# First attention: the preparation steps of the next sequence are placed in other quads

**Profiler page.** How to read it: one execution, slowest core, us unless ns; L and a number is a source line. 1 busy time by engine, 2 the same in 40 slices (tenths; PEclk the granted TensorE clock), 3 DMA queues, 4 the chain that set the end, 5 groups by cost and what they waited for, 6 DMA issues and landing times. The chain is left out here.

```text
span 2190.4 us, 44750 instructions
## 1 busy us (share of the span) xinstructions
PE 1638.2 (75%) x11768; PEld 1212.6 (55%) x11768; DVE 1709.4 (78%) x4420; ACT 1397.8 (64%) x4344; POOL 1183.9 (54%) x1560
## 2 busy tenths in 40 slices
PE   3888888854888888896888888793956666666466
PEld 2666666631556566583566656583635455454355
DVE  4887777766888888645888888656779999999744
ACT  2998788873666677643667767635865555555445
POOL 1665566633666666103666666100078999999500
PEclk9999999986999999997999999897988989989878
DMA  5000000000000000000000000000043434434101
GB/s 155 14 2 1 1 1 1 1 1 0 1 1 0 0 0 1 1 0 0 2 0 0 0 0 1 1 0 1 8 165 144 141 147 153 149 139 153 39 11 39
DMA packets 28876, 80.90 MB, mean 37 GB/s; under 512 B 6868, under 2 KB 19264, under 8 KB 20416
## 3 DMA queue, kind: packets, MB, share of 16 engines
q1 hardware_dynamic: 28736, 79.44, 10.2%
HBM read 76.81 MB, written 2.62 MB: 36 GB/s over the span
## 5 line engine op out<-in xcount | busy, mean ns | idle before, releaser
L1571 PE MATMUL ps<-Y,ident 128*128 128x256 f32 x1024 | 283.6, 433 | 173.3 <-POOL Y L1455 97.1
L760 POOL TENSOR_SCALAR w_probs<-w_probs,w_sum 128x192 f32<-128x192 f32 (+1 forms) x512 | 252.3, 512 | 220.2 <-DVE w_sum L895 220.2
L1571 PEld LDWEIGHTS ps<-Y,ident 128*128 128x128 f32 x1024 | 214.3, 217 | 239.1 <-POOL Y L1455 109.9
L1497 ACT ACTIVATE ps<-m_dt,m_A 128x255 f32 (+1 forms) x512 | 213.3, 462 | 204.5 <-DVE ps L1528 136.8
L442 POOL TENSOR_SCALAR a_probs<-a_probs,a_sum 128x256 f32<-128x256 f32 x512 | 242.1, 492 | 169.5 <-DVE a_sum L544 169.5
L1449 POOL TENSOR_TENSOR Y<-m_bcb,m_du 128x1024 f32<-128x1024 f32 x128 | 300.7, 2366 | 25.7 <-PE ps L1571 24.9
L811 ACT ACTIVATE w_probs<-w_scores,w_min 128x192 f32<-128x192 f32 (+1 forms) x512 | 212.2, 417 | 147.8 <-DVE w_min L889 146.8
L483 ACT ACTIVATE a_probs<-a_scores,a_min 128x256 f32<-128x256 f32 x512 | 253.7, 502 | 19.0 <-DVE a_min L538 19.0
L750 POOL TENSOR_TENSOR w_rs<-w_qk,w_xpos 128x256 f32<-128x256 f32 x256 | 234.8, 949 | 43.9 <-DVE w_qk L864 41.9
L933 PE MATMUL ps<-w_qkv,w_hT 128*128 128x512 f32 x384 | 199.8, 658 | 74.6 <-DVE Y L908 63.7
L538 DVE CUSTOM_DVE_ANT_0 a_scores<-ps,a_dist 128x256 f32<-128x256 f32 x512 | 186.5, 420 | 58.7 <-PE ps L622 32.7
(11 more groups left out here) (181 smaller groups left out, 3894.9 us busy)
## 6 DMA issues: line engine op xcount, KB each, us to landing
m_bcb<-m_bc_rows SPq DMA_DIRECT2D x64, 1024.0 KB, 4.7
X<-in_x SPq DMA_DIRECT2D x4, 512.0 KB, 6.6
out_x<-X SPq DMA_DIRECT2D x8, 256.0 KB, 2.3
w_qkv<-in_wqkv SPq DMA_DIRECT2D x2, 768.0 KB, 4.6
a_copies_in<-in_copies SPq DMA_DIRECT2D x1, 1024.0 KB, 6.5
g_w<-in_w SPq DMA_DIRECT2D x2, 341.0 KB
a_rope<-in_rope SPq DMA_DIRECT2D x1, 512.0 KB, 4.0
w_wo<-in_wo SPq DMA_DIRECT2D x2, 256.0 KB, 4.9
```

Of the source, the lines that this page charges most:

```text
L760: e.tensor_scalar(pr, pr, SM[:, m, s, j:j + 1], 1.0, ALU.mult, ALU.mult).then_inc(S["n_ready"], 1)
L1497: e.activation(decay(k)[:, n * SEQ + 1:(n + 1) * SEQ], DT[:, ch, bass.ds(i, 1), 1:SEQ].rearrange("p a s -> p (a s)"), ACT.Exp, scale=A[:, ...
L1571: ins = e.matmul(ps[:, ABANK + m, ch * SEQ:(ch + 1) * SEQ], ident[:, :], HB[:, k % NH, n, :], start=(k == 0 and n == 0), stop=(k == NPC - ...
```

**Timings so far.**

- time, median of 3 (lowest, highest): 2197.35 us (2195.11, 2197.75)
- profiled execution: time, span: 2192.14 us, 2190.4 us
- busy in the whole span: PE 1638.2, DVE 1709.4, ACT 1397.8, POOL 1183.9 us
- busy from 110 to 160 us (50 us): PE 44.29, DVE 42.48, ACT 45.70, POOL 33.07 us
- busy from 260 to 310 us (50 us): PE 42.17, DVE 38.13, ACT 41.52, POOL 30.84 us
- granted TensorE clock in these two stretches: 1.00, 0.97 of full speed

**Task.**

```python
def _L0_attn_ref(x, Wq, Wk, Wv, Wo):       # x: 16 sequences x 256 x 128, 16 heads of 8
    q, k, v = (x @ Wq.T), (x @ Wk.T), (x @ Wv.T)      # split into heads
    q, k = _rope(q, sin, cos), _rope(k, sin, cos)
    scores = einsum('bhqd,bhkd->bhqk', q, k) / sqrt(dk) + slopes * rel   # rel = -|i-j|
    attn = softmax(scores)
    out = einsum('bhqk,bhkd->bhqd', attn, v)
    return out @ Wo.T
x = x + layernorm(_L0_attn_ref(layernorm(x), ...))
...
```

**Modification.** On POOL the adds for Q and K go ahead of the division of the same step. On ACT the high part is taken at the end of step 4 in place of the start of step 5. On DVE the low part goes from the end of step 5 to its start, ahead of `move`. PE makes copy stacks 0, 1 and 2 in steps 5, 6 and 7 and stack 3 in step 0 of the sequence's own pass, in place of 0 and 1 in step 6 and 2 and 3 in step 7; the moves to SBUF follow. The output projection on PE goes from step 5 to step 6. Operations and their sizes stay as they are.

```diff
--- before.py
+++ after.py
@@ -442,9 +442,9 @@
                                 e.tensor_scalar(pr, pr, SM[:, u, 4 * q + j:4 * q + j + 1], 1.0, ALU.mult, ALU.mult).then_inc(S["n_ready"], 1)
 
                         def step(n, before, cur, ahead):
-                            lagged(divide, 1, n, before, cur)
                             if ahead is not None:
                                 prepare(*ahead, n)
+                            lagged(divide, 1, n, before, cur)
                         run(e, step)
 
                     @block.scalar
@@ -466,10 +466,11 @@
                                     e.activation(VM[:, u, :, :, o, o * ADK:(o + 1) * ADK],
                                                  ps[:, XBANK + 1, 0:SEQ].rearrange("p (t o j c) -> p t o j c", t=TPB, o=4, c=ADK)[:, :, o, :, :],
                                                  ACT.Copy).then_inc(S["vm_ready"], 1)
-                            if n == 5:
-                                e.wait_ge(S["qk_ready"], i * 2 + 2)
-                                past(e, S["x_psum"], i * 4)
-                                e.activation(QKh[:, :, :], QK[:, :, :], ACT.Copy).then_inc(S["high_ready"], 1)
+
+                        def split(i, u):
+                            e.wait_ge(S["qk_ready"], i * 2 + 2)
+                            past(e, S["x_psum"], i * 4)
+                            e.activation(QKh[:, :, :], QK[:, :, :], ACT.Copy).then_inc(S["high_ready"], 1)
 
                         def spread(i, u, s):
                             e.wait_ge(S["x_psum"], i * 4 + s + 1)
@@ -499,8 +500,12 @@
                             if cur is not None:
                                 exps(*cur, n)
                             lagged(evac, 3, n, before, cur)
-                            if ahead is not None and n in (6, 7):
-                                spread(*ahead, 2 * (n - 6) + 1)
+                            if ahead is not None and n == 4:
+                                split(*ahead)
+                            if ahead is not None and n == 6:
+                                spread(*ahead, 1)
+                            if cur is not None and n == 0:
+                                spread(*cur, 3)
                             if before is not None:
                                 finish(*before, n)
                         run(e, step)
@@ -521,15 +526,16 @@
                                     past(e, S["qk_ready"], i * 2)
                                     e.tensor_tensor(rot[:, x, :, :].rearrange("p a t -> p (a t)"), ps[:, XBANK + 1 - x, :],
                                                     rope[:, 2 * x:2 * x + 2, :].rearrange("p a t -> p (a t)"), ALU.mult).then_inc(S[ready], 1)
-                            if n == 5:
-                                e.wait_ge(S["high_ready"], i + 1)
-                                e.tensor_tensor(QKl[:, :, :].rearrange("p a t -> p (a t)"), QK[:, :, :].rearrange("p a t -> p (a t)"),
-                                                QKh[:, :, :].bitcast(F32).rearrange("p a t -> p (a t)"), ALU.subtract).then_inc(S["low_ready"], 1)
-                            if n in (6, 7):
-                                s = 2 * (n - 6)
+                            if n in (5, 7):
+                                s = n - 5
                                 e.wait_ge(S["x_psum"], i * 4 + s + 1)
                                 past(e, S["s_psum"], (i - 1) * NQ)
                                 e.tensor_copy(QKX[:, u, s, :, :].rearrange("p a t -> p (a t)"), ps[:, XBANK, :]).then_inc(S["x_even"], 1)
+
+                        def rest(i, u):
+                            e.wait_ge(S["high_ready"], i + 1)
+                            e.tensor_tensor(QKl[:, :, :].rearrange("p a t -> p (a t)"), QK[:, :, :].rearrange("p a t -> p (a t)"),
+                                            QKh[:, :, :].bitcast(F32).rearrange("p a t -> p (a t)"), ALU.subtract).then_inc(S["low_ready"], 1)
 
                         def move(i, u, q):
                             past(e, S["p_ready"], 4 * (i * NQ + q - 1))
@@ -560,6 +566,8 @@
                                     e.bn_stats(flat(STAT[:, k, :]), flat(Z[:, k, :])).then_inc(S["stat_done"], 1)
 
                         def step(n, before, cur, ahead):
+                            if ahead is not None and n == 5:
+                                rest(*ahead)
                             if cur is not None:
                                 move(*cur, n)
                             lagged(invert, 1, n, before, cur)
@@ -596,20 +604,22 @@
                                 for t in range(TPB):
                                     ins = e.matmul(ps[:, XBANK + 1, t * P:(t + 1) * P], xT[:, t * P:(t + 1) * P], W[:, 4, :], start=True, stop=True)
                                 ins.then_inc(S["v_psum"], 1)
-                            if n in (6, 7):
-                                for s in (2 * (n - 6), 2 * (n - 6) + 1):
-                                    if s == 0:
-                                        e.wait_ge(S["low_ready"], i + 1)
-                                        e.wait_ge(S["rot_k"], i + 1)
-                                    elif s == 1:
-                                        e.wait_ge(S["vm_ready"], i * 4 + 4)
-                                    else:
-                                        e.wait_ge(S["x_odd"] if s % 2 else S["x_even"], i * 2 + 1)
-                                    for x in range(2):
-                                        for m, part in enumerate((QKh, QKl)):
-                                            ins = e.matmul(ps[:, XBANK + s % 2, x * SEQ:(x + 1) * SEQ], copies[:, s, 2 * x + m, :], part[:, x, :],
-                                                           start=(m == 0), stop=(m == 1))
-                                    ins.then_inc(S["x_psum"], 1)
+                            if n in (5, 6, 7):
+                                copy_out(i, n - 5)
+
+                        def copy_out(i, s):
+                            if s == 0:
+                                e.wait_ge(S["low_ready"], i + 1)
+                                e.wait_ge(S["rot_k"], i + 1)
+                            elif s == 1:
+                                e.wait_ge(S["vm_ready"], i * 4 + 4)
+                            else:
+                                e.wait_ge(S["x_odd"] if s % 2 else S["x_even"], i * 2 + 1)
+                            for x in range(2):
+                                for m, part in enumerate((QKh, QKl)):
+                                    ins = e.matmul(ps[:, XBANK + s % 2, x * SEQ:(x + 1) * SEQ], copies[:, s, 2 * x + m, :], part[:, x, :],
+                                                   start=(m == 0), stop=(m == 1))
+                            ins.then_inc(S["x_psum"], 1)
 
                         def scores(i, u, q):
                             gp, qt, rp = quads[q]
@@ -648,7 +658,7 @@
                             ins.then_inc(S["pv_done"], 1)
 
                         def finish(i, u, n):
-                            if n == 5:
+                            if n == 6:
                                 e.wait_ge(S["oT_ready"], i + 1)
                                 for t in range(TPB):
                                     ins = e.matmul(ps[:, OBANK + u, t * P:(t + 1) * P], OT[:, t * P:(t + 1) * P], W[:, 5, :], start=True, stop=True)
@@ -657,6 +667,8 @@
                         def step(n, before, cur, ahead):
                             if cur is not None:
                                 scores(*cur, n)
+                                if n == 0:
+                                    copy_out(cur[0], 3)
                             if before is not None:
                                 finish(*before, n)
                             if ahead is not None:
```

**Predicted.** ScalarE was taken to bound the first attention, busy 45.70 of 50 us. The terms -0.18 + 0.30 - 0.39 = -0.27 us per sequence, times 15, gave -4.1 us, so 2193.3 us, range 2180 to 2206 us.

**Outcome.** The kernel now needs 1.2% more time.

The changed kernel takes 2220.47 us (median of 4 runs, 2214.68 to 2225.22) against 2196.23 us for the kernel before (median of 4 runs, 2191.46 to 2197.75). The ratio is 1.0125, with a 95% interval from 1.0084 to 1.0165: it is slower by 24 us. The profiled execution took 2218.29 us.

What follows compares the result with a forecast made beforehand.

Steps and rivals of the forecast that it cites:

- ScalarE's wait of 1.38 us for the add goes, and most of it returns as a wait for the move behind the low part: First attention, start of the high part: 1.38 us wait per sequence ends, but exponentials of quad 5 gain only 0.18 us.
- The scores of quad 6 come late, 0.3 us lost: TensorE's later scores of quad 6 delay ScalarE's exponentials there: an estimated 0.3 us lost per sequence.
- the wait of 0.39 us at quad 3 goes: ScalarE at quad 3: last spread goes behind its step 0 eviction, step 1's transposes come sooner; 0.39 us may go.
- TensorE's wait for the low part, 0.9 us, comes one step sooner: TensorE, copies ahead of step 5's transposes: the 0.9 us wait comes one step sooner and delays quad 6's scores.
- The strongest way to the other side, 2208 us: 0.9 us wait lands in full on quad 6's exponentials, quad 3's wait stays: 0.72 us times 15, about 11 us.

**Why the prediction was wrong.**

The measured outcome, 1.25% slower (2220.47 against 2196.23 us), has one main cause: the granted clock of TensorE. In the changed kernel the first copy stack stands in step 5 ahead of the transposes and waits for the low part, so that TensorE stops for 2.3 us in every pass. Behind 12 of 15 such stops the granted clock falls to 0.50. In one of them TensorE stops from 339.86 to 342.16 us, and the clock is 0.50 from about 343.0 to about 349.9 us; in half of the twelve the low clock lasts about half as long. A pass (from one sequence's split of Q and K to the next) of 24.9 us then becomes one of 26 to 28 us, and 14 passes together take 26.7 us more than in the kernel before. With TensorE given useless products in that wait, and ScalarE's wait of 1.10 us for the moved scores of quad 5 left as it was, the clock stayed at 1.00 in all nine passes without a loop turn and the kernel took 2185.72 us, a ratio of 0.9968 (0.9946 to 0.9991) to the kernel before; 29.4 us came back over the 14 passes. The page "TensorE: Matmul & The Clock Gate" of the Trainium skill says (Part 1) that the throttled clock is the default and that activity releases it. The trace agrees: in the pass told above the clock was back at 1.00 behind a stretch in which TensorE was busy without a gap (from 342.16 to 349.9 us).

Point by point:

- *ScalarE's wait of 1.38 us for the add goes, and most of it returns as a wait for the move behind the low part.* Right in mechanism and size: the exponentials of quad 5 were forecast 1.74 us behind the start of the high part (326.98 - 325.24), and they start 1.72 us behind it (342.48 - 340.76), after a wait of 1.10 us. The high part itself waits for nothing. With the adds put first alone, and the low part left behind the move, no wait returned, the pass went from 25.14 to 23.64 us and the kernel to 2178.91 us (ratio 0.9936).
- *The scores of quad 6 come late, 0.3 us lost; the wait of 0.39 us at quad 3 goes.* Right where the clock stays up: in such a pass ScalarE waits 0.41 us at quad 6 and not at all at quad 3. The sum of these waits is -1.38 + 1.10 + 0.41 - 0.39 = -0.26 us, forecast -0.27, and the pass measured 24.89 against 25.14 us, which is -0.25. That the sum comes out so exactly is in part luck: the waits give -0.28 and 0.41 us where -0.18 and 0.30 us were forecast, and these two misses cancel. Two runs bear out where the waits come from: with the first stack's copies alone moved behind the weighing, the wait at quad 6 went, and with all stacks put back into steps 6 and 7, the wait at quad 3 returned (0.38 us).
- *TensorE's wait for the low part, 0.9 us, comes one step sooner.* This is the step that failed, twice. The wait did not only move: it had been short (0.71 us at the matmul; the 0.9 us is that of the weight load) since the transposes and the weighing of step 5 and the scores of quad 6 ran ahead of it, and between the scores and the copies of step 5 nothing runs, so it became 2.30 us. By itself this cost little: where the clock stayed up, 0.41 us at quad 6. But the stop was priced as a delay of the work behind it alone; that the clock falls behind it, for all of that work, was in no term, and this is the loss.
- *The strongest way to the other side, 2208 us.* It priced the same stop as a delay, 0.72 us per pass with the gain taken off. The loss was 26.7 us / 14 = 1.9 us per pass. Priced so, even this way lay too low, and the range ended at 2206 us, below it.

The trace of before had the warning. Behind the turn of the hardware loop, from one of its rounds to the next, TensorE stands still for 3.73 us, and then runs at half clock. The first instruction after the stop, in TensorE's timeline:

```profile
340.77 0.66 PE L622 MATMUL ps<-a_qkx 32*128 32x256 f32 x4 [3.73 <-DVE a_min L538]
```

The stretches behind it (length, busy time and count of PE, PEld, DVE, ACT and POOL, then the granted clock, DMA share and GB/s):

```profile
341.00:342.00 1.00, 1.00 (x7) 0.78 (x6) 0.76 (x4) 1.00 (x5) 0.99 (x3) 0.50 0.00 0
...
343.00:344.00 1.00, 1.00 (x8) 0.67 (x12) 1.00 (x5) 1.00 (x6) 0.62 (x2) 0.50 0.00 0
```

Of its 14 passes the five with such a turn stood at 0.84 to 0.94, the others at 1.00. A change that gives every pass a stop of more than half that length should have had this as its rival, with a price taken from these rows.

What stays open: why 3 of the 15 stops were not followed by a fall. They are as long as the others (2.30 us at 317.27 us), and no run here tells them apart; all three come in the pass behind one with a loop turn, but so do two of the twelve. Nor was the same stop put into the kernel before by itself.

**What to carry to other kernels.**

When an instruction that waits is moved up in TensorE's list, work out what used to run during the wait: here a wait that had been hidden behind transposes grew from 0.71 to 2.30 us. Then look whether the trace shows the granted clock falling behind stops, and price a new stop by the clock as well as by the delay; here the clock cost about ten times what the whole reordering gave (over 14 passes 29.4 us came back with the stop filled, and that kernel was then 2.7 us ahead of the kernel before). Put the independent work ahead of the waiting one: with the copies moved behind the transposes of the same step, the changed kernel took 2180.88 us. And try the parts of a change one by one: GpSimd's adds placed ahead of the division gave 0.64% alone.

**What the runs showed of the hardware.**

- A stop of TensorE of 2.3 us was followed by a granted clock of 0.50 in 12 of 15 cases; in one of them TensorE had started again at 342.16 us and the fall came at about 343.0 us, with work running.
- With the copy stacks put back into steps 6 and 7, a stop of 1.32 to 1.39 us ahead of the scores of quad 6, with two waits of 0.24 us shortly ahead of it in one of them, was also followed by a fall, shorter, in 4 of the 9 passes without a loop turn. With only the first stack's copies moved behind the weighing, a stop of 0.64 us in the same place was followed by none in 9 such passes.
- Products that nobody reads made the changed kernel about 1.6% faster, since they held the clock (ratios of 0.9968 with them and 1.0125 without, each to the kernel before).
